# Third count ahead of the exponentials, two last half passes in fewer steps, bias after the down projection

**Profiler page.** How to read it: one execution, slowest core, us unless ns; L and a number is a source line. 1 busy time by engine, 2 the same in 40 slices (tenths; PEclk the granted TensorE clock), 3 DMA queues, 4 the chain that set the end, 5 groups by cost and what they waited for, 6 DMA issues and landing times.

```text
span 932.1 us, 13761 instructions
## 1 busy us (share of the span) xinstructions
PE 754.3 (81%) x4052; PEld 493.1 (53%) x4052; DVE 563.4 (60%) x1738; ACT 455.5 (49%) x1315; POOL 318.6 (34%) x906
## 2 busy tenths in 40 slices
PE   0858687849996998979189898988799878989887
PEld 0425444535473633456055575655576556766666
DVE  1555463652143227997887968884989886982212
ACT  0332242213311258656257665888558888557131
POOL 2132202330401036634154555355425454442111
PEclk9978986967997899979677965786886889779989
DMA  9000000000000000000000000000000000000000
GB/s 330 16 1 1 1 1 1 0 1 0 1 1 0 3 1 1 2 2 2 0 2 2 4 2 2 2 2 2 1 7 9 1 3 1 2 13 1 1 12 11
DMA packets 7113, 10.35 MB, mean 11 GB/s; under 512 B 1216, under 2 KB 5952, under 8 KB 7008
## 3 DMA queue, kind: packets, MB, share of 16 engines
q1 hardware_dynamic: 7008, 9.23, 2.9%
HBM read 8.13 MB, written 1.05 MB: 10 GB/s over the span
## 4 chain that ended last, share of the span: by engine, by line
PE 46%; DVE 17%; ACT 8%; issue 6%; DVEq 1%; ACTq 0%; POOL 0%
PE ps L874 6%; PE ps L836 6%; PE ps L845 5%; PE ps L1696 4%; ACT a_junk L1871 4%; PE ps L856 4%; PE ps L1640 3%; PE ps L1507 3%; PE ps L1716 2%; DVE a_below L2244 2%; DVE a_below L2251 2%; DVE a_m L2249 2%; PE ps L1701 2%; DVE a_y L2206 2%; DVE a_mb L2299 1%
## 5 line engine op out<-in xcount | busy, mean ns | idle before, releaser
L1871 ACT ACTIVATE a_junk<-a_y,a_thr 128x260 bf16<-128x260 f32 (+3 forms) x256 | 140.9, 559 | 0.0
L1894 ACT ACTIVATE a_prT<-ps 128x256 f32<-128x256 f32 (+3 forms) x128 | 48.7, 431 | 55.4 <-PE ps L1701 55.4
L845 PE MATMUL ps<-f_tm,b1l 128*128 128x256 f32 (+1 forms) x192 | 73.0, 510 | 2.9 <-ACT f_aT L926 1.6
L836 PE MATMUL ps<-xnT,w 128*128 128x256 f32 (+1 forms) x192 | 68.0, 497 | 1.8 <-ACT f_wT L916 0.9
L2046 POOL TENSOR_TENSOR a_place<-a_rank,a_c 128x60 f32<-128x60 f32 x32 | 11.4, 357 | 160.3 <-ACT a_junk L1871 145.0
L2244 DVE SCALAR_TENSOR_TENSOR a_below<-a_y,a_thr 128x260 f32<-128x260 f32 (+3 forms) x128 | 65.9, 555 | 0.5 <-DVE xn L2312 0.5
L2251 DVE MATCH_REPLACE8 a_below<-a_m,a_below 128x260 f32<-128x260 f32 (+3 forms) x128 | 60.4, 478 | 0.0
L2206 DVE TENSOR_SCALAR_CACHE_REDUCE a_y<-ps,a_little 128x260 f32<-128x260 f32 (+3 forms) x64 | 33.1, 548 | 42.5 <-PE ps L1643 37.3
L2249 DVE MAX8 a_m<-a_below 128x8 f32<-128x260 f32 (+3 forms) x128 | 56.7, 484 | 0.0
L2253 DVE MAX8 a_m<-a_below 128x8 f32<-128x260 f32 (+3 forms) x128 | 56.5, 482 | 0.0
L2299 DVE TENSOR_SCALAR a_mb<-a_y,a_thr,a_lift 128x260 bf16<-128x260 f32 (+3 forms) x128 | 49.6, 449 | 7.3 <-ACT a_flags L1879 7.1
(11 more groups left out here) (362 smaller groups left out, 1824.1 us busy)
## 6 DMA issues: line engine op xcount, KB each, us to landing
w2a<-in_w2a SPq DMA_DIRECT2D x1, 1536.0 KB, 13.8
w_in<-in_w_in SPq DMA_DIRECT2D x1, 1288.0 KB, 9.0
x<-in_x SPq DMA_DIRECT2D x1, 1024.0 KB, 5.1
w<-in_w SPq DMA_DIRECT2D x1, 1024.0 KB, 11.7
out<-x SPq DMA_DIRECT2D x8, 128.0 KB, 1.8
w_out<-in_w_out SPq DMA_DIRECT2D x1, 512.0 KB, 10.0
b1l<-in_b1l SPq DMA_DIRECT2D x1, 512.0 KB, 12.4
wq<-in_wq SPq DMA_DIRECT2D x1, 512.0 KB, 9.2
```

The source lines that it names most:

```text
L836: pe.matmul(self.hidden_bank(r, f), T.w1[:, k, f * P:(f + 1) * P], xT[:, k, :], stop=False, start=(k == 0 and (r < BATCH or f % 2 == 0)), ...
L845: pe.matmul(self.hidden_bank(r, f), T.b1l[:, f * P:(f + 1) * P], self.tm[:, s, self.cols(r)], start=False, stop=True, skip_group_check=Tru ...
L1871: act.activation(junk[:, u % 2, 0:width(g)], y[:, g % YR, u, 0:width(g)], ACT.Sign, bias=bias(u), scale=-1.0, accum_out=out[:, g % 2, u:u ...
```

**Old kernel.**

- median of three runs: 932.92 us
- profiled execution: 933.83 us
- its span: 932.1 us
- TensorE, matmul (PE) busy: 754.3 us, 81%
- VectorE (DVE) busy: 563.4 us, 60%
- ScalarE (ACT) busy: 455.5 us, 49%
- GpSimd (POOL) busy: 318.6 us, 34%
- mean granted TensorE clock: 0.839 of full

**Reference program.**

```python
probs = softmax(x @ Wr + br)                 # 8 experts, rank 16
w, idx = top_k(probs, 2)
base = x @ W1 + b1                           # 256 -> 1024
l1 = ((x @ A1) @ B1) * 2.0                   # of each chosen expert
ca = gelu(base + l1) * w                     # two hidden vectors a token
out = ca.sum(experts) @ W2 + w.sum() * b2 + ((ca @ A2) @ B2) * 2.0

scores = q @ k / 4, masked causally          # 16 heads of 16, 4 prefix keys
attn = softmax(scores where among the top 64, else -inf)
```

**Modification.**

- ScalarE makes the third count of group k-2 before the pieces of `own_first` and the exponentials, and no longer after them.
- Half passes 4 and 5 (`QUICK`) take four of the eight hidden slices at a time in two offsets, then both rank sums in one offset and both down projections in the next; they end at offset 8 and not 10. GpSimd scales two pairs in each of two offsets.
- In half passes 2 and 3 the first rank operation of VectorE moves from the end of offset 7 to the start of offset 8.
- In the first FFN the bias is added after the down projection's result, tile by tile, and no longer before it.

```diff
+    def bias_tile(self, dve, r, t):
+        return dve.scalar_tensor_tensor(self.x_tile(r, t), self.T.rows[:, R_B2:R_B2 + DM], self.wsum[:, r % 2, t:t + 1],
+                                        self.x_tile(r, t), ALU.mult, ALU.add)
...
     def dve_out(self, dve, r, t):
         until = self.tiles_until(r)
-        dve.wait_ge(self.s_xa, until + self.tiles(r))
         dve.wait_ge(self.s_dn, until + (t + 1 if r < BATCH else 2))
-        dve.scalar_tensor_tensor(self.x_tile(r, t), self.down_out(r, t), self.w[:, r % 2, t:t + 1], self.x_tile(r, t),
-                                 ALU.mult, ALU.add).then_inc(self.s_x, 1)
+        if r >= BATCH:
+            dve.wait_ge(self.s_xa, until - BATCH * TPB + self.tiles(r))
+        last = dve.scalar_tensor_tensor(self.x_tile(r, t), self.down_out(r, t), self.w[:, r % 2, t:t + 1],
+                                        self.x_tile(r, t), ALU.mult, ALU.add)
+        if r < BATCH:
+            last.then_inc(self.s_xd, 1)
+            dve.wait_ge(self.s_xd, until + t + 1)
+            last = self.bias_tile(dve, r, t)
+        last.then_inc(self.s_x, 1)
...
+QUICK = (4, 5)
...
 def tensor_first(F, pe, r, o):
-    if o == 2:
+    if r in QUICK and o >= 4:
+        if o < 6:
+            for f in range(4 * (o - 4), 4 * (o - 4) + 4):
+                if f % 2 == 0:
+                    F.pe_base(pe, r, f)
+                    F.pe_base(pe, r, f + 1)
+                F.pe_slot(pe, r, f, 0)
+        elif o == 6:
+            F.pe_ranks(pe, r, 0)
+    elif o == 2:
...
 def tensor_second(F, pe, r, o):
-    if o == 2:
+    if r in QUICK and o >= 4:
+        if o < 6:
+            for f in range(4 * (o - 4), 4 * (o - 4) + 4):
+                F.pe_slot(pe, r, f, 1)
+        elif o == 6:
+            F.pe_ranks(pe, r, 1)
+        elif o == 7:
+            F.pe_down(pe, r, 0)
+            F.pe_down(pe, r, 1)
+    elif o == 2:
...
 def vector_first(F, dve, r, o):
-    if o == 3:
+    if r in QUICK and o >= 4:
+        if o == 7:
+            F.dve_ranks_first(dve, r)
+            F.dve_mix_pair(dve, r, 2)
+            F.dve_mix_pair(dve, r, 3)
+            F.dve_ranks_second(dve, r)
+    elif o == 3:
         F.dve_route(dve, r)
+    elif o == 8:
+        F.dve_ranks_first(dve, r)
...
 def vector_second(F, dve, r, o):
-    if o == 1:
+    if r in QUICK and o > 4:
+        if o == 6:
+            F.dve_mix_pair(dve, r, 0)
+            F.dve_mix_pair(dve, r, 1)
+        elif o == 8:
+            F.dve_out(dve, r, 0)
+            F.dve_out(dve, r, 1)
+    elif o == 1:
...
-    elif o == 7:
-        F.dve_ranks_first(dve, r)
...
+                if valid(k - 2):
+                    act.wait_ge(s_thr2, k - 1)
+                    count(k - 2, lambda u: thr2[:, k % 2, u:u + 1], c2, s_c2, s_rank)
                 own_first(k)
                 if k - LAG + 1 == 0:
                     fetch_flags(k - LAG + 1)
                 if valid(k - LAG):
                     exponents(k - LAG)
-                if valid(k - 2):
-                    act.wait_ge(s_thr2, k - 1)
-                    count(k - 2, lambda u: thr2[:, k % 2, u:u + 1], c2, s_c2, s_rank)
                 own_second(k)
...
-                    elif 5 <= o <= 8:
+                    elif r in QUICK and 5 <= o <= 6:
+                        F.pool_scale_pair(pool, r, 2 * (o - 5))
+                        F.pool_scale_pair(pool, r, 2 * (o - 5) + 1)
+                    elif r not in QUICK and 5 <= o <= 8:
                         F.pool_scale_pair(pool, r, o - 5)
```

More of the change, by code:

```diff
@@ L678, in __init__ @@
         self.s_xa = sem("xa")
+        self.s_xd = sem("xd")
         self.s_x = sem("x")
@@ L1014, in dve_masked @@
         dve.tensor_tensor(self.tm[:, 1, own], self.tm[:, 1, own], self.tm[:, 0, own], ALU.subtract).then_inc(self.s_tm, 1)
+    def bias_tile(self, dve, r, t):
+        return dve.scalar_tensor_tensor(self.x_tile(r, t), self.T.rows[:, R_B2:R_B2 + DM], self.wsum[:, r % 2, t:t + 1],
+                                        self.x_tile(r, t), ALU.mult, ALU.add)
     def dve_bias(self, dve, r):
-        T = self.T
         dve.wait_ge(self.s_w, r + 1)
         for t in range(self.tiles(r)):
-            dve.scalar_tensor_tensor(self.x_tile(r, t), T.rows[:, R_B2:R_B2 + DM], self.wsum[:, r % 2, t:t + 1],
-                                     self.x_tile(r, t), ALU.mult, ALU.add).then_inc(self.s_xa, 1)
+            self.bias_tile(dve, r, t).then_inc(self.s_xa, 1)
     def dve_mix(self, dve, r, part=range(FT)):
@@ L1172, in vector_slot @@
         F.dve_masked(dve, r)
-    elif n == FRONT + FT:
-        F.dve_bias(dve, r)
     elif n in (14, 15):
@@ L1222, in scalar_first @@
 def scalar_first(F, act, r, o):
-    if o == 2:
+    if r in QUICK and o >= 4:
+        if o < 6:
+            for f in range(4 * (o - 4), 4 * (o - 4) + 4):
+                F.act_gelu(act, r, f, 0)
+    elif o == 2:
         F.act_turn(act, r)
@@ L1234, in scalar_second @@
 def scalar_second(F, act, r, o):
-    if o == 2:
+    if r in QUICK and o >= 4:
+        if o < 6:
+            for f in range(4 * (o - 4), 4 * (o - 4) + 4):
+                F.act_gelu(act, r, f, 1)
+    elif o == 2:
         F.act_ranks_in(act, r)
@@ L2332, in _ @@
             F.dve_normed(dve, 1)
-            F.dve_bias(dve, 0)
             F.dve_mix(dve, 0)
```

**Effect.** Run time went up by 2.3%.

The changed kernel takes 955.58 us, the median of four runs (953.51 to 955.96), against 932.53 us before (four runs): about 23 us slower. The ratio on record, over all these runs, is 1.0231 (95% interval 1.0195 to 1.0267). The forecast was 926.5 us, in a range of 914 to 939.

What follows compares the result with a forecast made beforehand. The prediction held that no single engine sets the pace in the middle of attention, TensorE being busiest. It summed 4 + 2 - 4 + 3 + 2.5 - 1 = 6.5 us gained, to 926.5 us, range 914 to 939.

Steps and rivals of the forecast that it cites:

- the count falls mostly into idle time and delays the exponentials little: Middle of attention: ScalarE idles 49.9 us for TensorE's masks inside the exponentials; the count ahead of them uses that time.
- 4 us gained by an earlier rank: TensorE stands 17.1 us in seven places ahead of the flag sum, which needs the rank; 4 us of it counted.
- The other side: Count delays exponentials half a microsecond in most of some 30 steps, bare end idles 4 us more: about 941 us; slower 0.23.
- The moved rank operation: 2 us expected: Second and third half passes: ends part of an 18.2 us wait in two places, at most 4 us, 2 counted.
- The short half passes: 1.5 us expected: End of the kernel: work moved into earlier steps; terms 4 us lost, 3 us and 2.5 us gained.
- 4 us more idle time at the bare end: Last pass's norm and routing: their waits lose the work that filled them and become bare, 4 us more idle.
- 3 us less idle time in the steps that take the work: Earlier steps that take the fourth half pass's second rank sum and two down projections: 3 us less idle.
- 2.5 us of waits for gelus that go away: Last pass: four slices at a time instead of two remove three waits for ScalarE of about 0.85 us, 2.5 us.
- The bias: 1 us lost expected: Bias after the down projection adds about 1 us ahead of attention's first norm.
- a forecast 6.5 us: Whole kernel: the summed gain of all terms, giving 926.5 us; faster by over 0.5% given 0.56.

**Why the prediction was wrong.**

**The main cause.** The kernel became slower because ScalarE makes the third count ahead of a step's exponentials. With that alone moved in the kernel before, it took 962.19 us against 932.5 us, 29.7 us more; with that alone put back in the changed kernel, it took 924.38 us against 955.58 us, 31.2 us less. By the traces, 26.9 and 26.8 us of this lie behind the first count; 23 us of them lie in 22 steps of the middle of attention, about 1.05 us a step, measured from tail exponential to tail exponential (the first exponential of each step).

The change laid on piece by piece gives the whole sum: the kernel before 932.5 us, with the later bias 919.49 us, with the moved rank operation as well 921.21 us, with the short half passes as well 924.38 us, and with the early count as well 955.58 us. So the measured 23 us are a loss of about 31 us, less a gain that nobody aimed at.

**The step that failed: "the count falls mostly into idle time and delays the exponentials little".** The sum held nothing for this delay; it cost about 27 us. The idle time was read off a total, ScalarE's 49.9 us of waiting for TensorE's masks. Those waits stand inside the exponentials, between the tail exponential and the main ones, and they did not shrink when the count was set ahead: 45.5 us in the changed kernel, 48.4 us with the count alone moved. TensorE makes the masks of a step's later heads behind the flag sum, which waits for the tail exponential (in step 24 of the changed kernel the flag sum started at 718.23 us and the later heads' scores at 718.71 us), so they move with it. Ahead of the exponentials there was little room: in 9 of the 22 steps from 10 to 31 the kernel before shows no gap on ScalarE from the last exponential of one step to the tail exponential of the next. The place where the count cost little was the old one: behind the exponentials ScalarE often had to wait for TensorE's values and its next piece anyway. With the count alone moved, its gaps from the last exponential of a step to the next tail exponential grew from 40.2 to 71.1 us in these 22 steps. In step 24 of the changed kernel the wait for the next piece grew from 0.91 to 3.31 us, and the tail exponential came 1.98 us later, counted from the piece.

**The flag sum was read for the wrong wait.** The prediction took TensorE's 17.1 us ahead of the flag sum as a wait for the rank, and counted 4 us gained by an earlier rank. The trace calls that wait "issue", that is, nothing it can show, and the flag sum waits for three things: the rank, the tail exponential of the group before, and an older copy on ScalarE that had ended 6 to 8 us earlier in all seven places. The trace of the kernel before has the ends of the first two. For group 25, the last operation of GpSimd's rank, ScalarE's tail exponential and TensorE's flag sum (start, length in us):

```profile
761.42 0.29 POOL L2066 TENSOR_SCALAR a_bad<-a_bad,tab 128x4 f32<-128x4 f32 x1
...
764.75 0.27 ACT L1887 ACTIVATE a_tailT<-ps 16x128 f32<-16x128 f32 x1
...
765.12 0.19 PE L1669 MATMUL ps<-a_bad,ones 128*1 128x4 f32 x2 [3.89 <-issue]
```

| flag sum of group | starts at | tail exponential ended | rank ended |
|---|---|---|---|
| 16 | 625.83 | 625.73 | 620.99 |
| 23 | 736.73 | 736.63 | 732.13 |
| 25 | 765.12 | 765.02 | 761.71 |

In all seven places the flag sum started 0.1 us after the tail exponential, with the rank ready 3.4 to 7.3 us before. So this was a wait for ScalarE, which the change made later: 34.9 us in the changed kernel. The term was not too large; it had the wrong sign.

**The other side was named, and priced too low.** The prediction gave the count's delay of the exponentials as the strongest way to a slower kernel, at half a microsecond a step; it was about 1.05 us a step, and 6.5 us more in the first steps, where the gelus of the first FFN's second pass stood behind the count. With the count behind those gelus the 6.5 us went away, and the time stayed at 955.67 us.

**The moved rank operation: 2 us expected, nothing seen.** The wait was read rightly: VectorE's wait for TensorE's rank sums, 18.2 us in two places before, was 18.4 us with the bias alone moved and 12.4 us with the rank operation moved as well. But these two kernels took 919.49 us and 921.21 us: that VectorE waits less there did not move the end.

**The short half passes: 1.5 us expected, none seen.** The prediction set 4 us more idle time at the bare end against 3 us less idle time in the steps that take the work and 2.5 us of waits for gelus that go away. The idle time between the last pass's first transpose and its first hidden slice is 7.7 us of TensorE and not 7.2 us (the gaps in its timeline, added up), so 0.5 us more and not 4 us. Of the three waits for gelus two are left, and the hidden slices take 16.3 us and not 17.3 us: 1 us and not 2.5 us. From that first transpose to the end the kernel takes 52.6 us and not 63.2 us. But the work that left this stretch is paid for in the steps that take it: with the count put back the kernel took 924.38 us with the short half passes and 921.21 us without, no gain.

**The bias: 1 us lost expected, 12.6 us gained.** Moved alone it gave 919.49 us against 932.08 us. The gain is not one of order on an engine: the kernel before without its exact search (a pass on VectorE that runs for a head only when a flag is raised), and with the bias where it was, took 917.85 us. With the bias added last, VectorE's search of 11 us, for which TensorE stood 16 us, is not run; the likely reason is that the sum rounds otherwise and one head's flag stays down. The trace before showed this step of 30.3 us among steps of 9 to 23 us; the prediction did not ask what it was. This gain was luck: the change was not made for it. Without it the changed kernel would have taken about 968 us, an estimate from 955.58 and 12.6 us that takes the two to add up.

**What to carry to other kernels.**

A total of waiting time says that an engine has slack, not where: before moving work into it, look at one step's timeline and find on which side of the moved work the gap stands. Where an instruction waits for several semaphores and the trace names none, set its start against the end of each of them; here 0.1 us against 3.4 us and more decided it. And where a branch depends on data, look for it in the trace before comparing two orders of arithmetic: a step twice as long as its neighbours is worth a look at its instructions.

**What the runs showed that was not expected.**

The order of two float additions was worth more time than the whole gain that the change was made for: 12.6 us against a forecast 6.5 us, through one raised flag. The prediction also left the clock out. From the tail exponential of step 10 to that of step 29, with more idle time, TensorE was granted 0.74 of the full clock in the changed kernel (490.26 to 802.65 us), against 0.78 before (490.15 to 783.29 us), and for the same 1746 matmul instructions it was busy 266.95 us and not 258.45 us. The two levels are 1.2 and 2.4 GHz; the shares are means over both. How much of the 1.05 us a step is this lower clock, which came with the idle time, and how much the count's own length, no run separates.
